# Mamba tower with MoE: layer 0's out_proj weights centred on the chip, another order of units, fillers in the norms, B columns computed in one block

## The edit

- In all four layers the weights of out_proj are centred on the chip; layer 0's are summed on VectorE between the conv taps and the copy of `dtlow`, and centred on POOL at the end of layer 0. The weights of layer 0 are loaded ahead of `A_log` of layers 1 to 3. Layer 0's norm takes the sum of squares on ScalarE; bn_stats and bn_aggr leave it.
- The factor of 512 moves from the bias of an exponential to the gain copy and to the centring before the experts.
- Filler matmuls on zeros stand in each of the norms of layers 0 to 2 (2, 2, 3; before 0, 0, 3), ahead of the gain rows.
- The B columns are computed after the last chunk of x_proj, both halves straight to their partitions (12 passes instead of 6), and are copied with one instruction behind the split of the B and C rows, instead of two ahead of it.
- `u` is transposed ahead of the C rows on TensorE.
- The units come in another order, and with that the slots of the ring; ScalarE forms `dtA` and the exponential for units 2, 3 and 6 in place of 3, 6 and 7, and POOL takes unit 7 in place of 2.

```diff
@@ -30,8 +30,8 @@
 PC = PATCH // 128
 EPS = 1e-5
 A_LOG_MAX = 80.0
-VAR_SCALE = 512.0 ** 2
-LN_ROOT_SCALE = math.log(512.0)
+ROOT_SCALE = 512.0
+VAR_SCALE = ROOT_SCALE ** 2
 OFF_DIAGONAL = -200.0
 E = 8
 PAIRS = E // 2
@@ -48,15 +48,15 @@
 NU = (2,) * 8
 UNITS = len(NU)
 U0 = tuple(sum(NU[:i]) for i in range(UNITS))
-DTA_ACT = (3, 6, 7)
+DTA_ACT = (2, 3, 6)
 PE_PAIRS = ((2, 3), (4, 5), (6, 7))
 CB_GROUPS = ((0, 1), (2, 3), (4,))
-ACT_ORDER = (("D", 0), ("K", 1), ("K", 2), ("D", 1), ("D", 5), ("K", 0), ("D", 4), ("D", 7), ("D", 2), ("D", 3),
+ACT_ORDER = (("D", 1), ("D", 0), ("K", 0), ("K", 2), ("D", 5), ("K", 1), ("D", 4), ("D", 3), ("D", 7), ("D", 2),
              ("D", 6))
-DVE_ORDER = (("B", 1), ("B", 0), ("V", 0), ("S", 0), ("S", 1), ("S", 5), ("S", 4), ("C", 5), ("S", 2), ("S", 7),
-             ("S", 3), ("C", 7), ("S", 6), ("C", 6))
-POOL_ORDER = (("A", 0), ("A", 1), ("A", 5), ("A", 4), ("A", 2), ("C", 1), ("C", 0), ("C", 4), ("C", 2), ("C", 3))
-PE_ORDER = (("P", 1), ("P", 0), ("P", 2), ("Y", 1), ("Y", 5), ("Y", 0), ("Y", 4), ("Y", 2), ("Y", 7), ("Y", 3),
+DVE_ORDER = (("B", 0), ("B", 1), ("V", 0), ("S", 1), ("S", 0), ("S", 5), ("S", 4), ("C", 5), ("S", 3), ("S", 7),
+             ("S", 2), ("C", 7), ("S", 6), ("C", 6))
+POOL_ORDER = (("A", 1), ("A", 0), ("A", 5), ("A", 4), ("A", 7), ("C", 1), ("C", 0), ("C", 4), ("C", 3), ("C", 2))
+PE_ORDER = (("P", 1), ("P", 0), ("P", 2), ("Y", 1), ("Y", 5), ("Y", 0), ("Y", 4), ("Y", 3), ("Y", 7), ("Y", 2),
             ("Y", 6))
@@ -80,7 +80,7 @@
 CONV_ORDER = ((0, 0), (1, 0), (2, 0), (1, 1), (3, 0), (2, 1), (1, 2), (3, 1), (2, 2), (3, 2))
 
 SPLIT = SCAN_ORDER[-1]
-SLOTS = (0, 1, 2, 3, 4, 0, 5, 1)
+SLOTS = (0, 1, 2, 3, 4, 5, 0, 1)
 SLOT_B, SLOT_C = 4, 5
 SCANS = UNITS + NU[SPLIT] - 1
 YC_DVE = len(HC_DVE) + NU[SPLIT] - 1
...
@@ -231,7 +230,7 @@
         dt_in = psX2[:, 0:C * PAD].rearrange("p (c n) -> p c n", c=C)[:, :, 0:NTOK]
         gain_in = psY[0:NTOK, 0:D]
         y_in = psY[:, 0:CT].rearrange("p (c n) -> p c n", c=C)
-        bT_out = psO[0:NTOK, 0:2 * NB_PE]
+        bT_out = psO[:, 0:NB_PE]
         uT_out = psO[:, 0:C * 128].rearrange("p (c n) -> p c n", c=C)
         ring = (psX2, psZ, psB[:, 1, :], psO, psB[:, 0, :], psC[:, 0, :])
         B_all, C_all = psB.rearrange("p b n -> p (b n)"), psC.rearrange("p b n -> p (b n)")
...
@@ -319,6 +318,7 @@
                 sp.wait_ge(dtw_zero, 1)
                 sp.dma_start(xpw_sb[:, 0, :, :], xp_w[0]).then_inc(ld_xp, 16)
                 sp.dma_start(dtw_sb[0:RANK + 1, 0, :], dt_w[0]).then_inc(ld_xp, 16)
+                sp.dma_start(outw_sb[:, 0, :, :], out_w[0]).then_inc(ld_lay[0], 16)
                 sp.dma_start(alog_sb[:, 1:LAYERS, :, :], a_log[:, 1:LAYERS, :, :]).then_inc(ld_alog, 16)
                 sp.wait_ge(ld_gate, 16)
                 for l in range(LAYERS):
@@ -329,8 +329,8 @@
                         sp.dma_start(inw_sb[:, l % 2, :, :], in_w[l]).then_inc(ld_in[l], 16)
                         sp.dma_start(xpw_sb[:, l, :, :], xp_w[l]).then_inc(ld_lay[l], 16)
                         sp.dma_start(dtw_sb[0:RANK + 1, l, :], dt_w[l]).then_inc(ld_lay[l], 16)
-                    sp.dma_start(outw_sb[:, l, :, :], out_w[l]).then_inc(ld_lay[l], 16)
-                    if l == 0:
+                        sp.dma_start(outw_sb[:, l, :, :], out_w[l]).then_inc(ld_lay[l], 16)
+                    else:
                         sp.dma_start(gtok_sb[:, :], gtok).then_inc(ld_g, 16)
                 sp.dma_start(wra_sb[0:DK, :], wr[:, 0, :]).then_inc(ld_ffn, 16)
                 sp.dma_start(wra_sb[DK:DA, :], wr[0:DA - DK, 1, :]).then_inc(ld_ffn, 16)
@@ -394,20 +394,23 @@
                 def x_proj(l):
 
                     for c in range(C):
-                        if c == C - 1:
-                            b_tokens(l, range(C - 1))
                         pe.wait_ge(xc_done, C * l + c + 1)
                         mm = pe.matmul(psB[:, 1, 0:PAD], xpw_sb[:, l, c, :], xc[:, c, :], start=(c == 0), stop=(c == C - 1),
                                        skip_group_check=True)
                     mm.then_inc(xp_mm, 1)
-                    b_tokens(l, (C - 1,)).then_inc(bT_mm, 1)
-
-                def b_tokens(l, chunks):
-
-                    for c in chunks:
-                        mm = pe.matmul(bT_out, xc[:, c, 0:NTOK], xpw_sb[:, l, c, 2 * NST + NB_DVE:3 * NST], start=(c == 0),
-                                       stop=(c == C - 1), skip_group_check=True)
-                    return mm
+                    b_tokens(l)
+
+                def b_tokens(l):
+
+                    for c in range(C):
+                        for h in range(2):
+                            mm = pe.matmul(bT_out[h * NTOK:(h + 1) * NTOK, :], xc[:, c, 0:NTOK], b_weights(l, c, h),
+                                           start=(c == 0), stop=(c == C - 1), skip_group_check=True)
+                    mm.then_inc(bT_mm, 1)
+
+                def b_weights(l, c, h):
+                    w = xpw_sb[:, l, c, 2 * NST + NB_DVE:3 * NST].rearrange("p (q h n) -> p q h n", h=2, n=2)
+                    return w[:, :, h, :]
 
                 def dt_proj(l):
                     pe.wait_ge(dtlow_done, l + 1)
@@ -418,7 +421,7 @@
 
                 def u_transposes(l):
                     pe.wait_ge(u_done, l + 1)
-                    pe.wait_ge(BT_done, 2 * (l + 1))
+                    pe.wait_ge(BT_done, l + 1)
                     for c in range(C):
                         for h in range(2):
                             mm = pe.matmul(uT_out[h * NTOK:(h + 1) * NTOK, c, :], u[:, c, :], ident[:, :],
@@ -480,10 +483,7 @@
                         mm.then_inc(y_mm, 1)
 
                 def out_proj(l):
-                    if l == 0:
-                        pe.wait_ge(ld_lay[0], 16)
-                    else:
-                        pe.wait_ge(outw_done, l)
+                    pe.wait_ge(outw_done, l + 1)
                     for c in range(C):
                         pe.wait_ge(yg_done, C * l + c + 1)
                         mm = pe.matmul(psO[0:NTOK, 0:D], yg[:, c, :], outw_sb[:, l, c, :],
@@ -547,8 +547,8 @@
                     x_proj(l)
                     dt_proj(l)
                     B_rows(l)
+                    u_transposes(l)
                     C_rows(l)
-                    u_transposes(l)
                     y_skip(l)
                     for step, i in PE_ORDER:
                         dict(P=outer_pair, Y=y_sum)[step](l, i)
@@ -557,10 +557,9 @@
                         residual_transposes()
                     if l < LAYERS - 1:
                         residual_in(l)
+                        keep_busy(BUSY["norm"][l])
                         if l + 1 < LAYERS - 1:
                             gain_rows(l + 1)
-                        else:
-                            keep_busy(BUSY["norm"])
                         norm_out(l)
                         keep_busy(BUSY["in_proj"])
@@ -707,10 +706,10 @@
                 def log_variance(s, scale, eps):
 
                     act.wait_ge(misc_set, MISC)
-                    if 0 < s < LAYERS:
+                    if s < LAYERS:
                         act.wait_ge(out_mm, s + 1)
                         act.activation(squares[:, :], psO[0:NTOK, 0:D], ACT.Square, accum_out=ssq[:, :]).then_inc(ssq_done, 1)
-                        act.wait_ge(ssq_done, s)
+                        act.wait_ge(ssq_done, s + 1)
                         act.activation(lnv[:, :], ssq[:, :], ACT.Ln, scale=scale / D, bias=eps).then_inc(lnv_done, 1)
                         return
                     act.wait_ge(mv_done, stat(s))
@@ -720,7 +719,7 @@
 
                     log_variance(l, VAR_SCALE, veps_col[:, :])
                     act.wait_ge(lnv_done, l + 1)
-                    act.activation(rdiag[:, :], dmask[:, :], ACT.Exp, scale=lnv[:, :], bias=root_col[:, :]).then_inc(rdiag_done, 1)
+                    act.activation(rdiag[:, :], dmask[:, :], ACT.Exp, scale=lnv[:, :]).then_inc(rdiag_done, 1)
 
                 def norm_scale(s):
@@ -761,7 +760,7 @@
                         norm_diag(l)
                         act.preload_act_table_set("silu_and_others")
                 norm_diag(LN1)
-                act.activation(rstd[:, :], lnv[:, :], ACT.Exp, scale=-0.5, bias=root_col[:, :]).then_inc(rstd_done, 1)
+                act.activation(rstd[:, :], lnv[:, :], ACT.Exp, scale=-0.5).then_inc(rstd_done, 1)
                 act.wait_ge(gap_done, 1)
                 act.activation(egap[:, :], gap[:, :], ACT.Exp).then_inc(egap_done, 1)
                 act.preload_act_table_set("gelu_and_others")
@@ -823,12 +822,6 @@
                 def x_proj_out(l):
                     dve.wait_ge(xp_mm, l + 1)
                     dve.tensor_copy(dtlow[0:RANK, 0:NTOK], psB[0:RANK, 1, 0:NTOK]).then_inc(dtlow_done, 1)
-                    dve.wait_ge(bT_mm, l + 1)
-                    for h in range(2):
-                        rows = slice(h * NTOK, (h + 1) * NTOK)
```

(42 more changed lines are left out.)

## The computation

```python
for l in range(4):
    xin, z = split(einsum(x, in_proj_w[l]))             # 192 -> 2 x 384
    xc = silu(causal_conv4(xin) + conv_b[l])
    dt, Bs, Cs = split(einsum(xc, x_proj_w[l]))          # 12, 16, 16
    dt = softplus(einsum(dt, dt_proj_w[l]) + dt_b[l])
    A = -exp(A_log[l])
    dA  = exp(dt[..., None] * A)                         # 384 channels x 16 states
    dBu = (dt * xc)[..., None] * Bs
    h_t = dA_t * h_(t-1) + dBu_t                         # over 16 tokens of an image
    y = sum_n(h * Cs) + xc * D[l]
    y = y * silu(z)
    h = einsum(y, out_proj_w[l])                         # 384 -> 192
    x = (h - mean(h)) / sqrt(var(h) + 1e-5) * ln_g[l] + ln_b[l] + x
x = layernorm(tok + x);  out = layernorm(x + moe(x))
```

## The kernel as it stood

| | |
|---|---|
| time, median of 3 runs (lowest, highest) | 125.61 us (125.56, 126.67) |
| profiled execution: its own time | 127.15 us |
| profiled execution: span of the slowest core (core 3) | 125.1 us |
| spans of cores 0 to 7 | 122.0, 124.4, 123.3, 125.1, 121.7, 123.3, 122.4, 123.4 us |
| mean granted clock of cores 0 to 7 | 0.999, 0.984, 0.986, 0.985, 0.998, 0.986, 1.0, 0.986 |
| granted clock from 32.2 to 36.0 us, cores 0 to 7 | 1.00, 0.62, 0.69, 0.55, 1.00, 0.63, 1.00, 0.66 |
| busy on core 3: PE, DVE, ACT, POOL | 109.7 (88%), 83.8 (67%), 69.7 (56%), 49.3 us (39%) |
| chain that ended last, by engine | PE 50%, DVE 16%, issue 12%, DMA 8%, ACT 6%, POOL 5% |

### One profiled run, no edit

One profiled execution on the slowest core, in us unless ns is written; L12 is line 12 of the kernel. 1 busy time (PEld: TensorE's weight loads), 2 busy tenths in 40 slices (PEclk: granted clock), 3 DMA queues, 4 the chain that ended last, 5 costly groups with the idle time before them and its releaser, 6 DMA issues.

```text
span 125.1 us, 2543 instructions; the slowest of 8 cores (121.7 to 125.1 us)
## 1 busy us (share of the span) xinstructions
PE 109.7 (88%) x880; PEld 81.3 (65%) x880; DVE 83.8 (67%) x226; ACT 69.7 (56%) x186; POOL 49.3 (39%) x65
## 2 busy tenths in 40 slices
PE   6869988996898899879889979898989999999970
PEld 2247867874896688668678748776874434747830
DVE  6706699976447999356899746599955489724121
ACT  0343789922567994177899146799703256417100
POOL 4001189934115995221899342499810000000000
PEclk9999999999679999999999999999999999999999
DMA  2876599500007799999999999999200000000000
GB/s 62 216 193 152 111 279 246 143 2 0 8 0 211 159 200 220 215 290 238 271 274 248 259 259 226 250 263 231 87 0 0 5 0 0 0 0 5 0 0 16
DMA packets 8068, 16.70 MB, mean 133 GB/s; under 512 B 1948, under 2 KB 4440, under 8 KB 8056
## 3 DMA queue, kind: packets, MB, share of 16 engines
q1 hardware_dynamic: 7112, 16.19, 53.4%
q10 hardware_dynamic: 944, 0.35, 1.4%
HBM read 16.49 MB, written 0.05 MB: 132 GB/s over the span
## 4 chain that ended last, share of the span: by engine, by line
PE 50%; DVE 16%; issue 12%; DMA 8%; ACT 6%; POOL 5%; ACTq 0%; DVEq 0%; POOLq 0%
PE psY L477 13%; PE psY L616 7%; DVE hs L864 6%; DMA pat_sb<-in_patches_dram 4%; PE psO L489 4%; DMA selc<-in_sel_dram 4%; PE psC L375 3%; POOL dtA L1098 3%; PE psZ L375 3%; PE psC L596 2%; PE psB L596 2%; DVE acc L820 2%; PE psX L607 2%; PE psB L400 1%; ACT rdiag L723 1%
## 5 line engine op out<-in xcount | busy, mean ns | idle before, releaser
L477 PE MATMUL psY<-hs,ident 128*128 128x192 f32 x128 | 24.1, 338 | 0.3
L477 PEld LDWEIGHTS psY<-hs,ident 128*128 128x128 f32 x128 | 20.3, 189 | 3.6 <-DVE hs L885 2.3
L1107 POOL TENSOR_TENSOR hs<-hs,Cb 128x384 f32<-128x384 f32 x20 | 19.5, 996 | 2.4 <-DVE hs L864 2.4
L692 ACT ACTIVATE dA<-dt,na_sb 128x60 f32<-128x60 f32 x72 | 17.7, 330 | 0.0
L1098 POOL TENSOR_TENSOR dtA<-dt,na_sb 128x384 f32<-128x384 f32 x20 | 16.7, 862 | 0.7 <-ACT dt L682 0.7
L526 PE MATMUL psY<-zeros 128*128 128x512 bf16 x31 | 9.6, 459 | 1.0 <-DVE zeros L929 1.0
L698 ACT ACTIVATE dA<-dtA 128x360 f32<-128x360 f32 x20 | 10.0, 501 | 0.3
L442 PE MATMUL psB<-Bd,uT 64*128 64x128 f32 x48 | 7.3, 286 | 1.7 <-ACT Cb L704 1.7
L616 PE MATMUL psY<-wo_sb,hs 128*64 128x192 f32 x96 | 8.5, 329 | 0.0
L712 ACT ACTIVATE squares<-psO 64x192 f32<-64x192 f32 x3 | 1.0, 323 | 13.1 <-PE psO L489 13.1
L774 ACT ACTIVATE dA<-hb 128x384 f32<-128x384 f32 x8 | 4.1, 521 | 6.4 <-DVE hb L1009 6.2
(11 more groups left out here) (175 smaller groups left out, 235.5 us busy)
## 6 DMA issues: line engine op xcount, KB each, us to landing
wo_sb<-in_wo_dram SPq DMA_DIRECT2D x8, 576.0 KB, 17.1
wia_sb<-in_wi_dram SPq DMA_DIRECT2D x8, 288.0 KB, 15.5
inw_sb<-in_in_w_dram SPq DMA_DIRECT2D x3, 576.0 KB, 7.2
bi_sb<-in_bi_dram SPq DMA_DIRECT2D x2, 768.0 KB
wib_sb<-in_wi_dram SPq DMA_DIRECT2D x16, 96.0 KB, 15.7
outw_sb<-in_out_w_dram SPq DMA_DIRECT2D x4, 288.0 KB, 2.9
xpw_sb<-in_xp_w_dram SPq DMA_DIRECT2D x4, 192.0 KB
wia_sb<-in_wi_dram SPq DMA_DIRECT2D x8, 96.0 KB, 15.7
```

What stands on the lines that cost most here:

```text
L477: mm = pe.matmul(y_in, ident[:, :], by_state(unit(hs, i), i)[:, :, n, :], start=False, stop=last, skip_group_check=True)
L692: a = act.activation(seqs(by_state(unit(dA, i), i)[:, c, n, :])[:, :, 1:T], seqs(dt[:, c, :])[:, :, 1:T], ACT.Exp, scale=na_sb[:, l, c, U0 ...
L1107: pool.tensor_tensor(by_state(unit(hs, i), i), by_state(unit(hs, i), i), Cb[:, U0[i]:U0[i] + n, :].unsqueeze(1).to_broadcast([128, C, n, N ...
```

## On the chip

Run time went down by 2.7%.

The changed kernel took 122.8 us (median; 122.36 to 122.99) beside 126.08 us of the kernel before (125.56 to 126.67) on the same chip: a ratio of 0.973, 95% interval 0.967 to 0.980. The forecast was 123.9 us, with a range of 122.3 to 125.2.

What follows compares the result with a forecast made beforehand. The prediction took one layer-to-layer chain, mostly TensorE, as the bound: 125.6 - 1.55 - 0.5 + 0.6 + 0.1 = 124.2 us, set to 123.9 since transposes and the freed third pair might give more; range 122.3 to 125.2.

Steps and rivals of the forecast that it cites:

- clock in layer 1: TensorE's clock behind layer 0's norm: two fillers and a shorter norm give full clock on all cores, minus 1.55 us.
- norm of layer 0: Layer 0's norm: 0.96 us from bn_stats to the logarithm, against layer 1's squares at 0.42 plus 0.03 hand-over; minus 0.5 us.
- B columns, transposes of u and order of units, four layers: Scan part of each layer: later B columns, less earlier transposes, units at zero; plus 0.15 us a layer, 0.6 in all.
- fillers in layer 1: The two filler matmuls in layer 1, counted as a cost of plus 0.1 us.
- Twelve passes behind the last chunk take 0.8 to 1.0 us, dt_proj starts 0.1 to 0.45 us later: B columns on TensorE: dt_proj queues behind twelve passes; later start, net of x_proj ending 0.33 us earlier, in each layer.
- Bd waits longer for its columns: Bd in each layer: would wait longer for the later B columns; no separate size given.
- The earlier transposes of u give back 0.15 to 0.2 us: Transposes of u in each layer: coming earlier, they return about 0.15 to 0.2 us of the B columns' cost.
- The new order of units counts as zero: Order of units in the scans: the new order was counted as no gain or loss.
- The way to the other side: Clock still drops on some core and POOL delays each layer's sums 0.6 us: about 127.5 us; chance of slower 0.05.
- The centring fell into idle time: Layer 0's weights: 0.74 us sum fits VectorE's 1.1 us free before dtlow; POOL has over 2 us free at layer's end.

## Looking back

### Why the forecast came out inside its range, and which steps missed

The kernel took 122.80 us instead of 126.08 us, 3.3 us less (ratio 0.973, interval 0.967 to 0.980). Two gains of about the same size make most of it: 1.54 us of TensorE clock behind the norm of layer 0, on the cores that had lost their clock there, and 0.44 to 0.46 us in each of four layers, 1.8 us, on every core, as the scans start earlier behind the new B columns. The rest is shorter norms. The parts are read from layer lengths, from the first in_proj matmul of a layer to that of the next (layer 3: to the first matmul behind the norm ahead of the experts). They add up to 3.85 us on a core that had lost its clock and to 2.31 us on one that had kept it. The 3.3 us between the medians lie between these two; how they divide over the slowest core of each timed execution is not shown.

| part | forecast | measured | shown by |
|---|---|---|---|
| clock in layer 1 | -1.55 | -1.54 | cores with and without the fall, 22.44 and 20.90 us; fillers put alone into the kernel before: 20.90 on all 8 |
| norm of layer 0 | -0.5 | -0.24 | layer 0 lost 0.70, of which 0.46 in its scan part |
| bias column out of the norms of layers 1 and 2 and the one ahead of the experts | not counted | -0.27 | exponential 0.44 to 0.35 us, three times |
| B columns, transposes of u and order of units, four layers | +0.6 | -1.8 | B columns and the order of u and the C rows put back together: 0.44 to 0.46 us a layer longer |
| fillers in layer 1 | +0.1 | 0 | without them, layer 1 took the same 20.36 us on the five cores that kept the clock |

- **The clock was right, to its size.** The forecast took minus 1.55 us from how much later the slowest core copied dtlow in layer 1 than in layer 3, which it ran at full clock. Five of eight cores showed a granted clock of 0.55 to 0.69 from 32.2 to 36.0 us and a layer 1 of 22.44 us. Two fillers alone, in the kernel before, brought all eight to 1.00 and 20.90 us. The whole change without the fillers of layers 0 and 1 lost the clock again on three of eight cores (21.63, 21.63 and 23.21 us, where the others had 20.36), so the shorter norm alone isn't enough.
- **"From bn_stats to the logarithm 0.96 us, while the squares take 0.42 us: minus 0.5 us" was too much.** The norm of layer 0 became 0.24 us shorter: 0.15 us up to the logarithm and 0.09 us in the exponential. Of the 0.96 us, 0.39 were no work on the statistics but a delay of ScalarE: its logarithm started 0.39 us behind bn_aggr, at 30.61 us. The delay stayed: in the changed kernel the squares of layer 0 start 0.40 us behind out_proj on all 8 cores, and 0.10 us behind it in layers 1 and 2. What holds ScalarE there stays open.
- **"Twelve passes behind the last chunk take 0.8 to 1.0 us, dt_proj starts 0.1 to 0.45 us later" had the wrong sign, and this is the step that failed.** From the first of the twelve B passes to the next instruction it was 0.45 us, 37 ns a pass; with four it had been 0.33 us, 83 ns a pass (the 0.40 us of the row that the forecast names run to the end of the last one). The forecast multiplied the price of passes that all write one half of the output partitions. In the trace such passes start 58 ns apart (the second 79 ns behind the first). The new ones go to the two halves in turn: the two of a pair start 6 to 7 ns apart, and the pairs 58 ns (79 for the second), so a pair costs what one pass did. With no B passes left ahead of the last chunk of x_proj, dtlow is copied 0.26 us earlier, and even behind all twelve passes dt_proj starts 4.32 us after the layer's first matmul instead of 4.49. With the B columns and their copies put back alone, dt_proj started at 4.50 us and a layer was 0.18 us longer.
- **"Bd waits longer for its columns" did not happen, and what the moved copy does was the gain.** Bd (B on a diagonal, on POOL) starts 4.80 us into the layer, against 4.87 before. With the copies of the B columns ahead of the split of the B and C rows on VectorE, POOL is already writing Bd when the split starts, 5.14 us into the layer; the split then takes 0.63 us and is ready at 5.78. With the copy behind it, the split starts at 4.42, takes 0.23 us and is ready at 4.65. The B and C rows follow it on TensorE: before, the C rows came late and delayed the transposes of u; now they could be over before u is there.
- **"The earlier transposes of u give back 0.15 to 0.2 us" mistook which edit gives it.** With the C rows put back ahead of u and nothing else, a layer took the same 20.36 us; with the B columns put back alone it took 0.18 us more, with both put back 0.44 us more. So 0.26 us are saved by either edit, and only without both does the late split put 16 passes in front of the transposes. The new B columns with their copy behind the split carry all of the 0.44 us by themselves. Whether the place of the copy alone would do it was not tested.
- **"The new order of units counts as zero" was nearly so.** The old order in the changed kernel cost 0.14 us a layer, since the fifth scan then waits for a decay that ScalarE has 0.14 us too late. With the B columns and the order of u and the C rows as before, but the new units, the layer was 0.09 us shorter than before, and the exponential explains all of that, so there the order of units gave nothing: it pays only once the scans start earlier.
- **The way to the other side, POOL delaying the sums by 0.6 us a layer, did not come.** The sums over the states start 10.87 us into the layer, against 11.06 before, and end at 16.67 us, against 17.12. POOL did become more of the last chain, 12% instead of 5%.
- **The centring fell into idle time, as forecast**, except on one core: there the weights landed late, the sum over them began at 13.41 us after a wait for the load, and layer 0 took 20.90 us instead of 20.76.

The sum of the forecast was -1.35 us, shaded to -1.7, for a core whose layers became 3.85 us shorter. That the time fell into the range was luck in good part: the range reached down to 122.3 us, and the kernel before measured 126.08 us beside the changed one and not the 125.6 us from which the forecast started. The same fall of 3.3 us from 125.6 would have ended at the lower bound.

### What to carry to other kernels

Where an instruction stands on an engine also decides what runs beside it: with a small copy moved behind it, the split of the rows ran before POOL's product instead of beside it and took 0.23 us instead of 0.63. A price per pass holds for its form alone; look whether the new passes go to other columns of the array before adding them up: here two passes to the two halves cost as much as one. Where some cores show a fallen clock behind a short idle stretch and others don't, price it by the two layer lengths, and fill the stretch: two fillers cost nothing there and gave 1.54 us.

### What the hardware showed that was not expected

- The clock fell on some cores and not on others with the same code and the same waits: with TensorE waiting 0.96 us ahead of the norm's product 5 of 8 cores lost it, with 0.71 us 3 of 8, with 0.50 us 1 of 8 in layer 1 of the kernel with fillers in layer 0 alone, and none in the kernel before, which has the same wait in layer 1. Behind two fillers in layer 0 none lost it, though 0.53 us of waiting were left there in the kernel before and 0.28 us in the changed kernel; so the length of that wait alone does not tell. Each count is of one profiled execution. The loss wasn't always the same: 1.54 us in the kernel before, 1.27 and 2.85 us in the changed kernel without fillers, the last with a clock of 0.50 from 32 to 36 us.
- Small matmul passes with 64 stationary columns that alternate between the two halves of the output partitions start in pairs, 6 to 7 ns apart, with 58 ns from pair to pair; those to one half start 58 ns apart each. The former have 6 moving columns and the latter 12.
- A VectorE operation on 128x64 elements took 0.63 us beside a POOL operation and 0.23 us ahead of it.
- The first instruction of ScalarE in the norm of layer 0 started 0.39 to 0.40 us behind what it waited for, in both kernels; in layers 1 and 2 it was 0.10 us. ScalarE had been idle for 3.8 us ahead of it in layer 0 and for 4.1 us in layer 1, so the idle time does not explain it.
